# Sheaf layer: 14 summed columns' products spread as shares over all 16 places

### What does this kernel compute?

```python
xs, xd = x[src], x[dst]                       # 400000 x 16 each
def reflection(a, b):
    h = relu(concatenate([a, b], axis=1) @ W1.T + b1)     # 64 hidden
    return h @ W2.T + b2
F_s = householder(reflection(xs, xd))
F_d = householder(reflection(xd, xs))
L_sd = -einsum('eki,ekj->eij', F_s, F_d)
msg_s = coef[:, None] * einsum('eij,ej->ei', L_sd, xd)
msg_d = coef[:, None] * einsum('eji,ej->ei', L_sd, xs)
out = x - zeros_like(x).at[src].add(msg_s) - zeros_like(x).at[dst].add(msg_d)
```

### What was edited?

`direct(i, r, n)` is what fills place n of 16. Before, it ran the whole columns from n * 14 // 16 to (n + 1) * 14 // 16. Now the 42 shares (14 columns by three parts, four matmuls each) are cut over the 16 places: two shares in six places, three in ten, and two in each of places 0 and 8. The products, their order and the semaphore counts are as before. The last two chunks, ahead of which no network work stands, still go by whole columns. Only the sheaf stage is touched.

```diff
+            def share(self, pe, i, r, t, s_):
+
+                if s_ == 0:
+                    pe.wait_ge(self.hot, i * self.cd + t + 1)
+                left = self.left[:, bass.ds(r, 1), s_, t, :].rearrange("p b m -> p (b m)")
+                for n in range(4):
+                    hot_q = self.hot_q[:, bass.ds(r, 1), t, n * self.BQ:(n + 1) * self.BQ].rearrange("p b q -> p (b q)")
+                    last = pe.matmul(self.acc[:, n, 0:self.BQ], left, hot_q, start=False, stop=False, skip_group_check=True)
+                if s_ == 2:
+                    last.then_inc(self.used, 1)
+
@@
                     def direct(i, r, n):
                         if not isinstance(i, int) or i > 1:
-                            sums.tensor(pe, i - 2, r, n * sums.cd // (2 * G), (n + 1) * sums.cd // (2 * G))
+                            for k in range(n * 3 * sums.cd // (2 * G), (n + 1) * 3 * sums.cd // (2 * G)):
+                                sums.share(pe, i - 2, r, k // 3, k % 3)
```

### What does the profiler show before the change?

The page is one execution under the profiler, slowest core; times in us unless marked ns, Lnnn a source line. Parts: engine busy times, 40 slices in busy tenths (PEclk is TensorE's granted clock), DMA queues, the critical chain, the costliest instruction groups (busy, mean ns, idle before and its releaser), DMA issues. The chain is left out here.

```text
span 23621.0 us, 356406 instructions
## 1 busy us (share of the span) xinstructions
PE 15965.1 (68%) x101982; PEld 11757.7 (50%) x101985; DVE 16376.4 (69%) x41313; ACT 4272.7 (18%) x8795; POOL 16637.8 (70%) x16857
## 2 busy tenths in 40 slices
PE   4211110266666655999964899999999927999993
PEld 3201110255555543777743555555555516777773
DVE  7669986277788753888871677777777735666664
ACT  0000000122222221211110222222222202222221
POOL 5777777677777766777753777777777756777775
PEclk6555555555555555999985899999999967999996
DMA  3211111111111111111120111111111121111112
GB/s 112 89 32 43 44 40 33 19 30 31 31 31 31 31 25 18 30 29 30 29 93 6 22 21 20 21 20 21 20 21 21 20 81 26 28 27 27 27 27 88
DMA packets 981842, 824.32 MB, mean 35 GB/s; under 512 B 570037, under 2 KB 882870, under 8 KB 972645
## 3 DMA queue, kind: packets, MB, share of 16 engines
q0 software_dynamic: 540576, 188.31, 6.6%
q1 hardware_dynamic: 348130, 299.26, 4.5%
q10 hardware_dynamic: 93024, 335.59, 3.6%
HBM read 420.88 MB, written 399.69 MB: 35 GB/s over the span
## 5 line engine op out<-in xcount | busy, mean ns | idle before, releaser
L1607 POOL DMA_INDIRECT msgs<-msg_msg,msg_pos x4875 | 4772.9, 979 | 1816.1 <-issue 1460.0
L1476 PE MATMUL sheaf_dps<-sheaf_dhotq,sheaf_dleft 128*128 x21000 | 3935.9, 339 | 5.4 <-DVE sheaf_dleft L1454 5.4
L1885 POOL DMA_INDIRECT sheaf_got<-table,sheaf_idx x3125 | 3087.1, 988 | 953.2 <-issue 953.2
L1029 POOL DMA_INDIRECT gat_got<-table,gat_idx x3125 | 2974.2, 952 | 953.5 <-issue 952.6
L1476 PE MATMUL msg_dps<-msg_dhotq,msg_dleft 128*128 x16500 | 3008.6, 337 | 0.0
L1476 PEld LDWEIGHTS sheaf_dps<-sheaf_dhotq,sheaf_dleft 128*128 x21000 | 2020.4, 100 | 1876.1 <-issue 716.7
L1040 POOL DMA_INDIRECT ring<-table,src_all x2325 | 2224.8, 957 | 732.5 <-issue 708.2
L1371 PE MATMUL place_look_ps<-place_nexts,place_hot_at 98*128 98x128 f32 x5250 | 1710.9, 464 | 1186.5 <-DVE place_same L1276 984.7
L1756 ACT COPY msg_flip<-msg_fps 128x384 f32<-128x384 f32 (+1 forms) x3000 | 1477.4, 492 | 4974.9 <-PE msg_fps L1699 4966.1
L1476 PEld LDWEIGHTS msg_dps<-msg_dhotq,msg_dleft 128*128 x16500 | 1660.9, 104 | 1063.1 <-issue 113.5
L360 PE MATMUL hist_s_counts<-hist_s_hot_k,hist_s_hot_a 128*98 128x128 bf16 x3125 | 362.8, 314 | 2584.7 <-DVE hist_s_hot_k L313 2584.7
(11 more groups left out here) (466 smaller groups left out, 28448.3 us busy)
## 6 DMA issues: line engine op xcount, KB each, us to landing
msg_ex<-ex SPq DMA_DIRECT2D x250, 400.0 KB
gat_sums<-gat_acc ACTq DMA_DIRECT2D x125, 675.0 KB, 3.1
msgs<-msg_msg,msg_pos POOLq DMA_INDIRECT x4875
tail_m<-msgs SPq DMA_DIRECT2D x21, 3000.0 KB
src_sums<-tail_acc ACTq DMA_DIRECT2D x21, 3000.0 KB, 16.5
gat_sums<-gat_acc ACTq DMA_DIRECT2D x125, 425.0 KB, 2.6
ring<-table,src_all POOLq DMA_INDIRECT x3125
ex<-zeros ACTq DMA_DIRECT2D x25, 2000.0 KB
```

The lines of the kernel that those rows point to most:

```text
L1029: pool.indirect_dma_start(got[b][:, j, :], None, table, bass.IndirectOffsetOnAxis(idx[b][:, j:j + 1], 0)).then_inc(gathered[b], 16)
L1476: last = pe.matmul(self.acc[:, n, 0:self.BQ], left, hot_q, start=False, stop=False, skip_group_check=True)
L1607: pool.indirect_dma_start(msgs, bass.IndirectOffsetOnAxis(pos[b][:, j:j + 1], 0), msg[b][:, j, :], None).then_inc(scattered[b], 16)
L1885: pool.indirect_dma_start(got[b][:, j, :], None, table3, bass.IndirectOffsetOnAxis(idx[b][:, j:j + 1], 0)).then_inc(gathered[b], 16)
```

### How long did it take before?

| | |
|---|---|
| time, median of 3 runs | 23501.42 us (23497.94 to 23551.34) |
| the profiled execution's own time | 23622.88 us |
| its span | 23621.0 us |
| sheaf stage with its products, from TensorE's first to its last | about 6025 us, 12995 to 19020 |
| in that stage (6027 us): PE busy | 5652.90 us |
| DVE busy | 4444.13 us |
| ACT busy | 1289.96 us |
| POOL busy | 4434.63 us |
| granted TensorE clock there | 0.96 of full speed |

### What was predicted before the run?

TensorE paced the sheaf stage at 47.6 us a chunk; freed of idle time, it would meet POOL's limit, a period of 46.6 us. Saving 1.0 us by 125 chunks from 23501 us gave 23375 us, range 23290 to 23490 us.

### Faster or slower?

The edit hardly moved the run time (-0.33%).

| | before | after |
|---|---|---|
| median of the program | 23507.01 us | 23433.11 us |
| ratio after / before | | 0.9967 (95% interval 0.9957 to 0.9978) |
| sheaf stage, first zero product to the copy of its sums | 12996.0 to 19020.5 us: 6024.5 us | 12964.4 to 18924.7 us: 5960.3 us |
| that stage / 125 chunks | 48.2 us | 47.7 us |
| a chunk in the middle of it, mean of 14000 to 18000 us | 47.5 us | 47.2 us |

The program became 74 us faster by the medians of all its runs. Some executions of the kernel before and of three experiments were in a slower state (about 25055 us for the kernel before) and are left out of the ratios and of the times from here on, but for one experiment's profiled execution of 24617.8 us, of which only the sheaf stage is read, as its extra time lies behind that stage. The kernel before then has 23502.78 us, and the gain is 70 us.

The account below looks back on a forecast made before the run.

Parts of the forecast that it names:

- TensorE sets the pace before: Sheaf stage, kernel before: TensorE paces it at 47.6 us a chunk and idles only 2.01 us at place 0, 0.56 at place 8.
- Two shares fill the idle time: the wait at place 8 goes, 0.6 us stay at place 0: TensorE, sheaf stage: two shares, about 1.4 us, move into each wait; about 1.95 us of idle time goes a chunk.
- The slow column behind the long wait is the lower clock, and may go too: TensorE, behind place 0's wait: 12 matmuls take 3.69 instead of 2.15 us, like half clock; another 1.5 us may go.
- its better case: TensorE, sheaf stage: the slow column goes as well, so TensorE alone would need 44 us a chunk, not 45.7 us.
- POOL takes over, at a period of 46.6 us: POOL, sheaf stage: 35.6 us busy plus 10.9 us ahead of 36 issues, 46.5 us; it can give back about 1.1 us.
- 1.0 us by 125 chunks gives 125 us: Sheaf stage: the period falls to 46.6 us, a gain of about 125 us of 23501 us, giving 23375 us.
- If POOL's longer instructions shorten too, the gain is larger: POOL, sheaf stage: should its longer instructions also shorten, the gain may reach 200 us instead of about 125 us.
- The way to a slower kernel, 0.1 us of addressing for each share: TensorE's queue: 42 shares cost 4.2 us a chunk, so about 48.7 us and 23630 us; slower given 0.05.

### Why the direction was right and the gain too large

The main cause: the change took 3.5 us out of the 47.5 us that TensorE needed for a chunk of the sheaf stage, and POOL, which spends 47.2 us on its 36 indirect DMAs a chunk, issued without a pause, let only 0.3 us of that through. Over the chunks from the eleventh on this is 31 us. Another 20 us come from the first ten chunks, of which several ran at TensorE's 44 us before VectorE began to wait for POOL's gathers, and 13 us from the end of the stage: together the 64 us that the stage shortened, of the 70 us measured for the program (23502.78 to 23433.11 us, ratio 0.9967, 0.9957 to 0.9978). With 3 of POOL's 11 scatters a chunk left out, the kernel before stayed where it was (ratio 0.9995) and the changed one took 23064.75 us, 455 us less than the kernel before, 430 us of it in the sheaf stage: that is about what the change gives where POOL isn't in the way.

Point by point:

- *TensorE sets the pace before.* Right. Relieving POOL of 3 scatters a chunk, and relieving it of the delays from VectorE's instructions, each left the kernel before at a ratio of 0.9995 (0.9984 to 1.0006 and 0.9983 to 1.0006).
- *Two shares fill the idle time: the wait at place 8 goes, 0.6 us stay at place 0* (the two of the 16 places that held no products before: the first of groups 4 and 0). Right. With 3 of POOL's scatters left out, 0.69 us stayed at place 0 and nothing at place 8.
- *The slow column behind the long wait is the lower clock, and may go too.* Right, and its better case came true. Before, the granted clock was 0.50 (1.2 GHz) for the column that took 3.69 us behind a wait of 2.01 us. That was so in 77 of 83 chunks and cost them 1.66 us each against the 6 where the column took 2.16 us. With 0.69 us of wait the clock stayed at 1.00 (2.4 GHz) and the products took 2.16 us. TensorE's chunk came to 44.03 us, where 44 to 45.7 us were forecast. In the changed kernel as it is, the clock still falls, after a wait of 2.44 us for the next chunk's input (0.53 from 15038.0 to 15041.5 us, around the products behind it), but TensorE has the time.
- *POOL takes over, at a period of 46.6 us.* The takeover was right, the period too low: it is 47.2 us. This is the term that was mis-sized. The forecast took POOL's busy time, 35.6 us a chunk, and its 36 issues with 0.30 us each as a fixed sum, 46.5 us, and all gaps beyond the 0.30 us as time to be given back. Those gaps did go (0.40 to 0.30 us ahead of a scatter, 1.1 us a chunk). But the busy time grew by 0.8 us to 36.3 us, since the scatters took 1108 instead of 981 ns, and so 0.3 us (47.53 to 47.23 us) instead of the forecast 1.0 us a chunk was left.
- *1.0 us by 125 chunks gives 125 us.* The program's time came nearer to this than the mechanism did, and that part is luck: a third of the forecast gain a chunk was there, and 33 of the stage's 64 us came from its first ten chunks and its end, for which the sum had no term of their own.
- *If POOL's longer instructions shorten too, the gain is larger.* It went the other way. Before, POOL waited for VectorE's messages ahead of its first scatter, and so the scatters began after VectorE's arithmetic on the vectors; only two gathers a chunk met it. Once POOL had no wait, its order slid against VectorE's: VectorE now began when the gathers had landed, POOL went on to its scatters at that time, and the scatters fell into VectorE's arithmetic. With the second input of five VectorE instructions moved to PSUM, of the same size and count, the scatters were back at 977 ns, a chunk took 45.6 us, and the program at 23271.21 us, ratio 0.9893 to the kernel before (0.9875 to 0.9910). On the kernel before the same edit gained nothing (0.9995, 0.9983 to 1.0006).
- *The way to a slower kernel, 0.1 us of addressing for each share.* It didn't happen. With 3 of POOL's scatters left out TensorE's chunk took 44.03 us, 1.96 us less than the 45.99 us of the chunks before in which the clock didn't fall, and 1.88 us of waits had gone: no cost of the cuts is left to find.

The Trainium skill, in SBUF — State Buffer, section "Who interferes with whom", says that a VectorE instruction with two SBUF inputs contends with a GpSimd instruction that reads SBUF, and that whoever comes second waits for the first to finish. The traces agree as far as POOL is the second: a scatter that started 0.09 us into such an instruction took 1.75 instead of 0.97 us. But a gather that began 0.04 us into one took its usual 0.95 us, and VectorE's instruction took 1.06 instead of 0.99 us: neither waited for the whole of the other. The same section names `tensor_tensor` as an operation that hadn't been seen to hold up DMAs issued by GpSimd; for these indirect DMAs the measurement says otherwise, and decides.

Three things aren't shown: what filling one of the two places alone would give, since neither was filled alone; why the POOL instruction is released about 0.12 us short of VectorE's end; and why the clock fell behind the same wait in some chunks and not in others.

### What carries over to other kernels?

When an engine that idles between others' work is given back its idle time, ask next how full the second engine is, and read that from its issues and gaps, not from its busy share: POOL's 75% busy from 14000 to 18000 us of the kernel before was a queue 98% full (46.5 of 47.5 us a chunk). Its busy time is no constant either. A wait also fixes where in the other engines' chunk its work falls, and once the wait goes, the work slides onto whatever it then meets. And a gain read as stage time over chunks mixes the steady period with the ends of the stage: read the period in the middle before it is explained. Here the next step would be on POOL or on VectorE's operands, not on TensorE, which has 3 us a chunk to spare.

### What did the runs show of the hardware?

- An indirect DMA's issue on POOL (128 rows, one index a partition) takes 0.94 to 0.97 us and 0.30 us of gap ahead of it. Where it begins well inside an elementwise instruction of VectorE with two f32 inputs (128x800) in SBUF, it is held up until about 0.12 us short of that instruction's end. Over 21 chunks of the changed kernel the scatters and gathers that began within the sum y + t (128x800) took 0.79 us more than an undisturbed one (0.945 us for a gather, 0.967 us for a scatter) on average, with 0.90 us of that instruction to go at their start. The same instruction with its second input in PSUM (0.99 us as well) cost them 0.04 us. The product of v with the dot products, which lie in PSUM in every kernel here, cost them nothing (0.00 us on average in the kernels before and after). Two inputs in SBUF aren't the only case: a gather or scatter that began within VectorE's copy of the gathered rows (128x400, one input) took 0.11 us more in the changed kernel, with 0.33 us of it to go. VectorE's one-hot masks (`tensor_scalar`, int16 to bf16, 8.8 us a chunk) and its reductions cost them less than 0.01 us.
- In the kernel before, from 14000 to 18000 us, a gather began just behind the start of the sum y + t in all 84 chunks. In 83 of them it began 0.030 to 0.044 us into the sum and wasn't held up, and the sum took 1.06 us instead of 0.99 us; in one it began 0.046 us into it, and took 0.82 us more.
- A wait of 2.01 us in TensorE, in a stage where it is otherwise busy, was followed in 78 of 84 chunks by a column at the lower clock for some of its time (3.01 to 3.85 us where others take 2.16 us), and in 6 by one of 2.16 us. Behind none of 84 waits of 0.56 us and 91 of 0.69 us did the clock fall.
